# Where the softmax probabilities of a causal attention are scaled: GpSimd or VectorE

**Profile.** How to read it: one execution, slowest core, us unless ns; L and a number is a source line. 1 busy time by engine, 2 the same in 40 slices (tenths; PEclk the granted TensorE clock), 3 DMA queues, 4 the chain that set the end, 5 groups by cost and what they waited for, 6 DMA issues and landing times.

```text
span 552.2 us, 6895 instructions; the slowest of 8 cores (542.8 to 552.2 us)
## 1 busy us (share of the span) xinstructions
PE 460.4 (83%) x2072; PEld 308.6 (56%) x2072; DVE 409.6 (74%) x430; ACT 246.1 (45%) x424; POOL 182.9 (33%) x137
## 2 busy tenths in 40 slices
PE   2899989998988993789999998991379973799995
PEld 2578877776666441334443333440257752699994
DVE  2567459995882799499999999999995948455644
ACT  3535356674373511345867674422313442244430
POOL 0064435774471112350233132743326635000001
PEclk9989877887878887579999998996579977699998
DMA  8700053442245054700000000000007203244501
GB/s 221 245 1 2 0 136 86 123 116 58 58 116 153 0 110 118 212 37 1 0 1 0 0 2 1 0 1 0 0 2 209 96 0 113 88 144 154 189 2 38
DMA packets 11667, 39.10 MB, mean 71 GB/s; under 512 B 2016, under 2 KB 2400, under 8 KB 10352
## 3 DMA queue, kind: packets, MB, share of 16 engines
q1 hardware_dynamic: 11632, 38.67, 24.1%
HBM read 38.14 MB, written 0.52 MB: 70 GB/s over the span
## 4 chain that ended last, share of the span: by engine, by line
PE 37%; DVE 31%; issue 20%; ACT 6%; POOL 4%; DVEq 1%; DMA 1%; POOLq 0%; SPq 0%; ACTq 0%
PE psum L109 8%; PE psum L110 7%; PE psum L111 7%; DVE s_state L1142 6%; DVE s_state L1151 4%; PE psum L364 3%; PE psum L438 3%; DVE s_state L1159 2%; PE psum L418 2%; ACT r_p L556 2%; DVE moments L129 2%; PE psum L406 2%; DVE s_exp L1119 2%; POOL var_eps L138 1%; PE psum L958 1%
## 5 line engine op out<-in xcount | busy, mean ns | idle before, releaser
L899 PE MATMUL psum<-f_xT,f_w 128*128 128x512 f32 x176 | 79.3, 606 | 2.1 <-ACT f_xT L1030 2.1
L1214 POOL TENSOR_TENSOR s_y<-s_y,s_state 128x1024 f32<-128x1024 f32 x16 | 37.9, 2372 | 109.5 <-DVE s_state L1159 109.5
L1151 DVE TENSOR_TENSOR_SCAN s_state<-s_decay,s_state 128x2048 f32<-128x2048 f32 x16 | 72.5, 4531 | 1.2
L138 POOL TENSOR_TENSOR var_eps<-mean_var,ln_eps 128x1 f32<-128x1 f32 x20 | 13.0, 648 | 143.5 <-DVE mean_var L131 143.5
L741 POOL TENSOR_TENSOR r_p<-r_p,r_inv_sum 128x768 f32<-128x768 f32 (+3 forms) x32 | 50.0, 1576 | 28.6 <-DVE r_inv_sum L680 28.5
L899 PEld LDWEIGHTS psum<-f_xT,f_w 128*128 128x128 f32 x176 | 33.3, 193 | 43.4 <-issue 43.4
L1043 ACT ACTIVATE s_decay<-s_dt,s_a 128x511 f32<-128x511 f32 x64 | 40.9, 709 | 13.7 <-DVE s_state L1151 13.6
L556 ACT ACTIVATE r_p<-psum,r_neg_max 128x384 f32<-128x384 f32 (+3 forms) x64 | 33.3, 527 | 30.0 <-DVE r_neg_max L661 17.8
L911 PE MATMUL psum<-f_down,f_hT 128*128 128x512 f32 x88 | 40.8, 619 | 0.0
L109 PE MATMUL psum<-w_xl,w_hi 128*128 128x256 f32 x128 | 37.1, 290 | 2.0 <-DVE w_xl L1637 2.0
L110 PE MATMUL psum<-w_xh,w_lo 128*128 128x256 f32 x128 | 37.0, 289 | 0.0
(11 more groups left out here) (190 smaller groups left out, 1091.3 us busy)
## 6 DMA issues: line engine op xcount, KB each, us to landing
w_raw<-in_w_chunks SPq DMA_DIRECT2D x8, 1536.0 KB, 6.5
f_words<-in_f_words SPq DMA_DIRECT2D x17, 512.0 KB, 5.4
f_scales<-in_f_scales SPq DMA_DIRECT2D x17, 256.0 KB, 5.5
r_raw<-in_wqkv SPq DMA_DIRECT2D x3, 1024.0 KB, 11.9
l_raw<-in_l_w SPq DMA_DIRECT2D x4, 768.0 KB, 10.8
x<-in_x SPq DMA_DIRECT2D x4, 256.0 KB, 5.0
r_raw_o<-in_wout SPq DMA_DIRECT2D x1, 1024.0 KB, 13.4
l_wo_raw<-in_l_wo SPq DMA_DIRECT2D x1, 1024.0 KB, 7.0
```

The costliest lines, as they stand in the source:

```text
L899: done = nc.tensor.matmul(plan.psum((what, t)), k.f_w[:, col:col + P], k.f_xT[:, c, :], start=c == 0, stop=c == NE - 1)
L1151: nc.vector.tensor_tensor_scan(flat, k.s_decay[:, n % 2].rearrange("p t l -> p (t l)"), flat, 0.0, ALU.mult, ALU.add).then_inc(k.s_state_o ...
```

**Starting point.**

- median of 3 runs: 550.46 us (549.54 to 553.70)
- the profiled execution, its own time: 553.73 us
- its span, slowest core: 552.2 us (all cores 542.8 to 552.2 us)
- PE busy: 460.4 us (83%)
- DVE busy: 409.6 us (74%)
- ACT busy: 246.1 us (45%)
- POOL busy: 182.9 us (33%)
- of that the scaling, L741, 32 operations: 50.0 us, mean 1576 ns

**Computes.**

```python
qkv = x @ Wqkv.T                    # q, k, v: 16 heads of 32, rotary embedding on q and k
scores = einsum('bhqd,bhkd->bhqk', q, k) * scale
scores = where(causal, -inf, scores)
attn = softmax(scores, axis=-1)     # exp(s - max) / sum
out = einsum('bhqk,bhkd->bhqd', attn, v)
return out @ Wout.T                 # then residual and layer norm
```

**Change tried.** The scaling of unit `u` leaves GpSimd, where it was one tensor_tensor over both heads with the inverse sums broadcast. VectorE does it right after the reciprocal of the same unit, as one tensor_scalar for each head with the inverse sum as a scalar of each partition, behind a wait on its own reciprocal.

```diff
         nc.vector.reciprocal(k.r_inv_sum[:, u % 2, :], k.r_row_sum[:, qt, 2 * pair:2 * pair + 2]).then_inc(
             k.r_inv_sum_ok, 1)
 
+    def normalise(u):
+
+        cols = (UNIT[u][0] + 1) * P
+        dve.wait_ge(k.r_inv_sum_ok, u + 1)
+        for j in range(2):
+            p = k.r_p[:, u % 4, j, 0:cols]
+            done = nc.vector.tensor_scalar(p, p, k.r_inv_sum[:, u % 2, j:j + 1], None, ALU.mult)
+        done.then_inc(k.r_p_ok, 1)
+
@@
         if 1 <= step <= UNITS:
             invert_sums(step - 1)
+            normalise(step - 1)
@@
     for step in range(STEPS):
-        if 1 <= step <= UNITS:
-            u = step - 1
-            cols = (UNIT[u][0] + 1) * P
-            pool.wait_ge(k.r_inv_sum_ok, u + 1)
-            p = k.r_p[:, u % 4, :, 0:cols]
-            nc.gpsimd.tensor_tensor(p, p, k.r_inv_sum[:, u % 2, :, None].broadcast_to([P, 2, cols]),
-                                    ALU.mult).then_inc(k.r_p_ok, 1)
         if ended(step - PROJECT):
             norm_rstd(k, pool, 0, ended(step - PROJECT)[1])
```

**After the run.**

| | before | after |
|---|---|---|
| median (lowest to highest) | 550.70 us (549.54 to 553.70, 4 runs) | 564.05 us (559.78 to 567.06, 4 runs) |
| the profiled execution, its own time | 553.73 us | 563.86 us |
| its span, slowest core (mean of the eight) | 552.2 us (546.9) | 562.3 us (557.3) |
| DVE busy | 409.6 us | 421.0 us |
| POOL busy | 182.9 us | 132.9 us |

The account below looks back on a forecast made before the run. VectorE was taken as the fullest engine in the first stretch, level with TensorE in the second: 24.9 us of multiplies and 2 us of waits, less about 8 given back and some idle time, delay 9.5 us; 560 us, 554 to 567.

Parts of the forecast that it names:

- the full engine in the first stretch: First attention, two query tiles: VectorE the fullest engine at its own pace, busy 40.34 of 44 us, TensorE 41.00.
- GpSimd's scaling was not waited for: First attention: taking GpSimd out of the way of the transposes returns nothing, since three steps of lead lie between.
- The loss: First attention: first stretch 6.5 us longer, second about 3 us, a delay of 9.5 us.
- come level with TensorE: Second stretch: VectorE reaches 26.5 + 13.5 - 3 = 37 us in 36, costing about 3 us more.
- The time given back: VectorE's operations no longer stretched by GpSimd: 6.6 us in unpacking, about 8 us with shifts and norms, 5 in first stretch.
- the size of the waits: First attention: VectorE's 32 waits on its own reciprocal, put at 2 us.
- 24.9 us of multiplies: 64 multiplies added to VectorE, sixteen of each width at 291 to 488 ns; about half in each stretch.
- the 3 us of the second stretch: Second stretch of the first attention: about 3 us longer, from a sum of 37 us in 36.
- the delay of the stage reaches the end: Behind the first attention: the next stage runs on VectorE too, so the 9.5 us reach the end: 560 us.
- The strongest way to the other side: First attention: waits of units shrink, multiplies fall into VectorE's gaps, TensorE sets the pace: 549 us; within 1% had 18%.
- the rivals: Experiments' alternatives to VectorE's full queue: B, TensorE gets probabilities too late; C, TensorE's clock or pace; no chance given.
- Late probabilities: Rival B, first attention: TensorE gets probabilities too late; one step more delay gives stage over 92.3, kernel 564 us or more.

**Why the prediction was right, and which of its terms were not.**

**The cause.** VectorE's time was on the path of the first attention already before the change, and the change added more to VectorE's queue than it took off. From the first to the last exponential, mean of eight cores, this stage takes 75.3 us without any scaling, with the scaling on GpSimd 84.4 us, on VectorE 92.3 us. In the full queue after the change about a third of what was added is not work but waiting: the multiply waits for the reciprocal issued right ahead of it. With the multiply moved behind the next unit's reciprocal, all 64 multiplies still on VectorE, the stage took 84.8 us and the kernel 1.0022 times before (0.9988 to 1.0055); with only that wait put back the stage took 90.7 us and the kernel 1.0122 times before (1.0042 to 1.0202).

The means also hold a share of TensorE's clock. With cores of like clock put side by side (mean us; the first stretch is that of query tiles 2 and 1, with 384 and 256 key columns, the second that of tiles 3 and 0, with 512 and 128):

| the scaling | first stretch, granted clock 0.92 or more | second stretch, granted clock 1.00 |
|---|---|---|
| left out | 42.2 (8 cores) | 32.3 (6 cores) |
| on GpSimd, the kernel before | 46.6 (4) | 35.4 (2) |
| on VectorE, one unit later | 49.0 (8) | 35.4 (6) |
| the same with the wait | 52.6 (6) | 37.3 (4) |
| on VectorE, the kernel after, two executions | 52.2 (10) | no core |

So at equal clock GpSimd's scaling cost the stage 7.5 us, the 64 multiplies on VectorE 9.9, and the wait 5.5 more. In its two profiled executions the kernel after had no core at 1.00 in the second stretch: all 16 stood at 0.76 to 0.87 and took 39.4 to 40.4 us, some 2 us over the 37.3 of nearly the same work at 1.00. These 2 us go with TensorE's clock, not with VectorE's queue. Whether the change brings the lower clock about stays open: with the later scaling and its wait four of eight cores were at 1.00.

**What held.** It was foreseen that VectorE is the full engine in the first stretch (tiles 2 and 1, which the forecast calls the two shorter ones; they are the two of middle length), that GpSimd's scaling was not waited for, and that the loss is larger there than in the second (tiles 3 and 0). The loss was forecast as 6.5 and 3 us; it was 5.5 and 2.4 us in the mean of the cores, 5.7 and 3.0 between those with the higher clock. In the second stretch VectorE was to come level with TensorE, and each was busy for 34.0 us, but of 39.9: neither is full. The multiplies were costed at 488, 422, 357 and 291 ns from another tensor_scalar of VectorE and took 484, 417, 350 and 284 ns. The time given back was put at about 8 us of VectorE's durations: in the unpacking, 16.7 us became 12.2, 9.0 became 6.9, and the shift went from 873 to 748 ns for each of ten, 7.9 us together; two operations of the layer norm gave 1.1 us more. The forecast of 560 us (554 to 567) held the measured 564.05.

**What missed, the size of the waits.** They were put at 2 us. 32 waits at 0.19 us, the difference between 0.26 and 0.07 us from the start of a reciprocal to the start of what follows, are 6.1 us. It did not show in the sum because another term was too large: 24.9 us of multiplies were added as durations, while operations in a full queue overlap by some 0.08 us (two of 417 ns take 0.75 us and the next starts 0.67 us after the first), so 64 of them take about 20 us of the queue. Two errors, of 4 and of 5 us, cancelled, which was luck. So was part of the 3 us of the second stretch: the sum given for it, 37 us in 36, makes 1 us, no row stood behind the other 2, and some 2 us there go with TensorE's clock, which the forecast did not name.

The Trainium skill, on the page "VectorE: DVE Perf Modes", section "The DRAIN you can't avoid", says of copies chained with a semaphore after each that "the semaphore costs nothing extra here"; its section "Rules for kernel authors" tells to save operations, not semaphores. This case's traces do not agree for a wait on the operation right ahead in the queue: 0.26 against 0.07 us between starts, and 5.9 us of stage for 32 of them. The measurement decides. The first of these two sections of the Trainium skill says that a result just written, when used as the next operation's scalar, needs such a semaphore or an operation in between; the second of these is what the faster variant does, where the multiply started 0.07 us behind the reciprocal ahead of it.

**What missed, behind the stage.** The forecast was that the delay of the stage reaches the end as it is. In the profiled executions the mean core was 10.4 us longer, 7.9 of it in the stage and 1.9 in the scan, all of that on two cores whose TensorE had a granted clock of 0.81 beside the scan: there the scan stage took 154.3 us, on the other six and on all eight before 146.7 or 146.8. A second set of runs of the same kernel had no such core in its profiled execution. Whether the change makes such stretches more frequent stays open: in the later runs 4 of 24 of the kernel before had a core whose mean clock was under 0.89, and 2 of 4 of the kernel after; with only the first stretch on VectorE it was 4 of 8, with the later scaling 1 of 10, and with its wait put back 3 of 5.

**The strongest way to the other side** was that the multiplies fall into VectorE's gaps and TensorE sets the pace, at 549 us. As the kernel was changed it did not happen. With the scaling one unit later the time nearly did come out so, at 1.0022 times before, but TensorE did not set the pace: on one core the first stretch took 49.2 us with VectorE busy 46.2 and TensorE 42.0. Only in the second stretch, at a granted clock of 1.00, did the move cost nothing, 35.4 us either way. So most of what made VectorE the dearer place was the wait between two neighbouring operations; without it the two engines cost the stage 7.5 and 9.9 us.

**Against the rivals.** Late probabilities were not the reason: a kernel that delivers them a unit later was faster. Nor was it TensorE in the first stretch, where most of the loss lies: it was busy 38.17 of 48.8 us after, at a granted clock of 0.98, and 41.00 of 44.0 us before at 0.81. In the second stretch TensorE's clock has a part. The kernel before took 35.4 us there at 1.00 and 38.6 to 38.8 at 0.76, and two cores of one execution, with VectorE busy 34.3 us on both, took 37.3 us at 1.00 and 39.8 at 0.91.

**What to carry to other kernels.**

Where an engine's queue is full, cost a move into it by starts, not by durations, and count every wait on the engine's own last operation: a producer and its consumer side by side in one queue cost 0.19 us each time here, and one unit of distance between them made that vanish. Freeing a second engine can pay for much of what is moved if its operations hold up those of the full one: here it gave 7.5 us of stage back, against 9.9 for the moved multiplies without their wait. Look for operations of the full engine whose mean duration is longer in this stage than elsewhere.

**What the runs showed of the hardware.**

An operation of GpSimd on SBUF held up VectorE's large operations from SBUF to SBUF and not those from PSUM: the maxima of 512 columns from PSUM took 679 ns beside it and 681 ns without it, while the unpacking's scale took 1670 and 1218 ns. When both engines were released by the same event, VectorE's first multiply (0.42 us) ran and its second stood until GpSimd's 1.65 us were over, and the stage grew by 26 us, nearly three times the 9.1 us by which the scaling on GpSimd had lengthened it, where its operations met other work. The Trainium skill, on the page "SBUF — State Buffer", section "Who interferes with whom", states that a pair of ports is shared by the two engines as an exclusive lock, held for a whole instruction by whoever came first; by that rule the trace agrees.

The scan stage changes its limiting engine with TensorE's clock: 712 ns a matmul at 0.81 made TensorE full and the stage 7.6 us longer, about 600 ns at 1.00 left VectorE the limit.

In the second stretch of the first attention TensorE's clock fell on some cores and not on others of one execution. On one that fell, TensorE had been busy for 2.45 of 5 us; its clock was 0.77 and then 0.55 in two windows of 5 us, and in the second of them it was full while VectorE was busy for 1.99 us. The stretch took 39.8 us instead of 37.3.
